# A two-layer perceiver block: three of the opening input transfers are issued from ScalarE's queue

### What is the reference?

```python
Q_char = _linear(char_emb, Wq_c, bq_c)          # tokens
K_sub, V_sub = _linear(ctx, Wk_s, bk_s), _linear(ctx, Wv_s, bv_s)   # context, 4 x 512 x 128
char2sub = einsum('bqk,bkh->bqh', softmax(Q_char @ K_sub.T * scale), V_sub)
Q_sub, K_char, V_char = ...                      # context queries, token keys and values
sub2char = _interp_linear(softmax(Q_sub @ K_char.T * scale) @ V_char, L_char)
gate = sigmoid(concat([char2sub, sub2char]) @ Wg.T + bg)
return gate * char2sub + (1 - gate) * sub2char
```

### What was edited?

Pair, the second half of ctxT and w0 are issued by ScalarE, behind its wait for the constant `half` and ahead of its first activation. The sync queue issues x, head, the first half of ctxT and then ctxN and the rest, and its wait for the first half is gone. Nothing else differs.

```diff
@@ the sync queue
             sp.dma_start(x0[:], A["x"]).then_inc(s["x_in"], 16)
             sp.dma_start(head[:], A["head"]).then_inc(s["head_in"], 16)
-            sp.dma_start(pair[:], A["pair"]).then_inc(s["pair_in"], 16)
-            for h in range(2):
-                half_ctx = slice(h * 2 * NCTX, (h + 1) * 2 * NCTX)
-                sp.dma_start(ctxT[:, half_ctx], A["ctxT"][:, half_ctx]).then_inc(s[f"ctxT{h}_in"], 16)
-            sp.wait_ge(s["ctxT0_in"], 16)
-            sp.dma_start(w0[:, W_VS:W_H], A["w0"]).then_inc(s["w0_in"], 16)
+            sp.dma_start(ctxT[:, 0:2 * NCTX], A["ctxT"][:, 0:2 * NCTX]).then_inc(s["ctxT0_in"], 16)
             sp.dma_start(ctxN[:], A["ctxN"]).then_inc(s["ctxN_in"], 16)
             sp.dma_start(con[:], A["con"]).then_inc(s["con_in"], 16)
@@ ScalarE
             a.wait_ge(s["half"], 1)
+            a.dma_start(pair[:], A["pair"]).then_inc(s["pair_in"], 16)
+            a.dma_start(ctxT[:, 2 * NCTX:], A["ctxT"][:, 2 * NCTX:]).then_inc(s["ctxT1_in"], 16)
+            a.dma_start(w0[:, W_VS:W_H], A["w0"]).then_inc(s["w0_in"], 16)
             a.activation(warm[:], half[:], ACT.Exp)
             a.wait_ge(s["mqk_mm"], 1)
```

### Where does the old version spend its time?

The page is one execution under the profiler, slowest core; times in us unless marked ns, Lnnn a source line. Parts: engine busy times, 40 slices in busy tenths (PEclk is TensorE's granted clock), DMA queues, the critical chain, the costliest instruction groups (busy, mean ns, idle before and its releaser), DMA issues.

```text
span 113.4 us, 2599 instructions
## 1 busy us (share of the span) xinstructions
PE 102.6 (90%) x989; PEld 85.9 (76%) x989; DVE 65.0 (57%) x206; ACT 49.6 (44%) x131; POOL 11.3 (10%) x37
## 2 busy tenths in 40 slices
PE   6999699989899999999999877989969979999991
PEld 6893479668598999999985534647847958899991
DVE  0313625684741766655744949699864594265552
ACT  5010622558462644244670869596800472042220
POOL 2400203401130100000013010101001000100000
PEclk9999999999999999999999999999999999999999
DMA  2777989999999940000000000000000000000000
GB/s 59 192 264 282 391 260 386 420 422 417 412 461 419 400 165 3 0 0 6 0 0 0 0 0 0 6 3 0 6 0 0 0 6 0 0 0 0 6 0 23
DMA packets 3339, 14.20 MB, mean 125 GB/s; under 512 B 504, under 2 KB 1152, under 8 KB 2432
## 3 DMA queue, kind: packets, MB, share of 16 engines
q1 hardware_dynamic: 3328, 14.04, 32.1%
HBM read 13.98 MB, written 0.07 MB: 124 GB/s over the span
## 4 chain that ended last, share of the span: by engine, by line
PE 70%; DVE 12%; DMA 10%; issue 2%; ACT 2%; SPq 1%; POOL 0%; DVEq 0%
PE PS L882 62%; DMA ctxT<-in_ctxT 5%; PE PS L1175 5%; DVE nmx L625 5%; DMA ctxN<-in_ctxN 5%; PE PS L887 1%; PE PS L1062 1%; DVE ex L464 1%; DVE um L483 1%; ACT xe L835 1%; DVE mx L462 1%; DVE ctxT L635 1%; DVE ctxN L635 1%; ACT vb L759 1%; POOL rs L325 0%
## 5 line engine op out<-in xcount | busy, mean ns | idle before, releaser
L882 PE MATMUL PS<-yT,wab 128*128 128x128 f32 x128 | 15.8, 277 | 0.2 <-DVE yT L546 0.2
L882 PEld LDWEIGHTS PS<-yT,wab 128*128 128x128 f32 x128 | 14.9, 192 | 0.4 <-DVE yT L546 0.4
L828 ACT ACTIVATE sa<-PS,head 128x128 f32<-128x128 f32 x32 | 9.2, 367 | 12.2 <-PE PS L882 12.2
L835 ACT ACTIVATE xe<-PS,nmx 128x512 f32<-128x512 f32 x16 | 10.8, 686 | 6.5 <-DVE nmx L625 6.5
L882 PE MATMUL PS<-blank 128*128 128x128 f32 (+1 forms) x69 | 12.1, 313 | 1.0 <-POOL blank L312 1.0
L569 DVE SCALAR_TENSOR_TENSOR hT<-PS,head,sa 128x128 f32<-128x128 f32 x32 | 9.1, 343 | 6.8 <-ACT sa L828 3.7
L1175 PE MATMUL PS<-head,xe 128*128 128x128 f32 x64 | 10.0, 284 | 2.2 <-ACT xe L835 1.4
L1175 PEld LDWEIGHTS PS<-head,xe 128*128 128x128 f32 x64 | 6.8, 141 | 6.7 <-ACT xe L835 4.4
L625 DVE TENSOR_REDUCE nmx<-PS 128x1 f32<-128x512 f32 x16 | 9.9, 684 | 3.3 <-PE PS L882 3.3
L882 PEld LDWEIGHTS PS<-blank 128*128 128x128 f32 (+1 forms) x69 | 10.1, 211 | 2.2 <-POOL blank L312 1.0
L882 PE MATMUL PS<-yT,wgu 128*128 128x128 f32 x72 | 9.5, 278 | 0.2 <-DVE yT L709 0.2
(11 more groups left out here) (213 smaller groups left out, 173.3 us busy)
## 6 DMA issues: line engine op xcount, KB each, us to landing
wab<-in_wab SPq DMA_DIRECT2D x4, 1024.0 KB, 14.0
wgu<-in_wgu SPq DMA_DIRECT2D x1, 2304.0 KB, 24.0
wdn<-in_wdn SPq DMA_DIRECT2D x4, 512.0 KB, 14.8
wdo<-in_wdo SPq DMA_DIRECT2D x1, 1152.0 KB, 26.1
ctxT<-in_ctxT SPq DMA_DIRECT2D x2, 512.0 KB, 6.3
ctxN<-in_ctxN SPq DMA_DIRECT2D x1, 1024.0 KB, 5.5
w<-in_w SPq DMA_DIRECT2D x1, 512.0 KB, 6.0
w<-in_w SPq DMA_DIRECT2D x1, 384.0 KB, 3.1
```

Source lines behind the costliest of these rows:

```text
L828: a.activation(sa[:, n % 4], PS[:, ab_banks(e, f)[0], f * P:(f + 1) * P], ACT.Silu, bias=cv(C_B1A + n)).then_inc(s["sa"], 1)
L835: a.activation(xe[:, n % 3], PS[:, n % NJ, :], ACT.Exp, bias=nmx[:, n:n + 1], accum_out=smx[:, n:n + 1]).then_inc(s["xe"], 1)
L882: return t.matmul(o, lhsT, rhs, start=start, stop=stop, skip_group_check=True)
```

### How long did it take before?

| what | value |
| --- | --- |
| median of 3 runs (lowest, highest) | 116.08 us (115.49, 116.25) |
| the profiled execution's own time | 115.67 us |
| its span in the trace | 113.4 us |
| busy: PE, DVE, ACT, POOL | 102.6, 65.0, 49.6, 11.3 us |
| granted TensorE clock | 1.00 |
| DMA | 14.20 MB in 3339 packets |

### What was predicted before the run?

The prediction took the first 21 us to decide, through a chain of waits over ctxT, the issue of the gate's weights, ctxN, then TensorE without a gap. Sum: 116.08 - 1.04 + 0.35 = 115.4 us, range 114.5 to 116.6.

### What happened to the run time?

Faster: a run takes 1.5% less time than it did.

The changed kernel took 114.28 us (median of 4 runs, 114.17 to 114.45) against 116.16 us (4 runs, 115.49 to 116.43): ratio 0.985, 95% interval 0.980 to 0.989. That is 1.88 us, where 0.7 was forecast and the range ended at 114.5.

The account below looks back on a forecast made before the run.

Parts of the forecast that it names:

- ctxN's wait is what there is to win: At the 32 products with ctxN: with ctxN there in time they end near 13.94 instead of 14.98, 1.04 us less.
- ctxN would be there by 12.8 us: At ctxN's landing: issued at about 2.4 us, the remaining 1.4 MB at 330 GB/s take 4.3 us, landing at about 12.8.
- head would come 0.35 us late beside pair and ctxT: At head's landing, just before 3.89 us: pair and half of ctxT in flight beside it cost 0.35 us.
- the time falls by what the span falls: For the whole kernel: the trace's terms, 1.04 us less and 0.35 more, were taken straight off 116.08 us.
- nothing is left to win at ctxT: At the score products: TensorE is busy until 8.21 us anyway and ctxT's second half is wanted only at 9.29; no gain.

### Why was the prediction wrong: a cost that did not come, and a share of the time outside the span?

**The main cause.** Before, TensorE stood waiting for ctxN, the second copy of the context, because its transfer was issued at 8.40 us, after a hold: the sync queue waited until the first half of ctxT, the first copy, had landed. ctxN came in at 13.86, while its partner p0T (the turned weights of the average) was complete at 13.35. With the change ctxN is issued at 2.09 and lands at 11.9, and p0T decides; the products start at 13.05 instead of 13.90, and all behind them moves by the same 0.85. Eight traces show how rigid it is: in each the span is the start of these products plus 99.5 us.

| kernel | ctxN issued | landed | second copy of p0T starts | products start | span |
| --- | --- | --- | --- | --- | --- |
| before | 8.40 | 13.86 | 12.92 | 13.90 | 113.4 |
| only the table load later | 8.66 | 13.80 | 13.22 | 13.85 | 113.4 |
| two queues, hold kept | 9.06 | 13.91 | 12.83 | 13.95 | 113.5 |
| pair alone moved, hold kept | 7.59 | 12.93 | 12.15 | 12.97 | 112.5 |
| hold alone removed | 3.51 | 12.7 | 12.93 | 13.04 | 112.6 |
| the change, first trace | 2.09 | 11.9 | 12.94 | 13.05 | 112.6 |
| the change, second | 2.09 | 11.9 | 13.85 | 13.97 | 113.5 |
| the change, third | 2.09 | 11.8 | 12.58 | 12.71 | 112.2 |

With the hold the wait for ctxN is there in four traces of four (0.67 to 1.16 us of idle TensorE); without it in none of four. But what pays is that ctxN lands earlier, and the hold is one way to that: with pair alone moved the wait stands, ctxN lands 0.93 us sooner, and the span is as short as the change's first. Over all executions (10 of each kernel, 25 of the kernel before on each chip) the means say:

| kernel | chip | mean time less by | mean span less by | mean time outside the span, and before |
| --- | --- | --- | --- | --- |
| hold alone removed | first | 0.53 us | 0.60 us | 2.21, 2.13 us |
| two queues, hold kept | first | 0.57 | 0.31 | 1.87, 2.13 |
| the change | first | 1.11 | 0.84 | 1.87, 2.13 |
| pair alone moved, hold kept | second | 1.17 | 1.00 | 2.02, 2.19 |
| only the table load later | second | 0.24 | 0.04 | 2.00, 2.19 |
| the change | second | 1.45 | 1.12 | 1.87, 2.19 |

The first two columns of differences are uncertain by 0.4 to 0.7 us (95%), those of the later table load by 1.1. So the change's 0.85 agrees with what all executions show. The share of each of its three moved transfers is not told apart, and moving pair alone, with the hold in place, may be worth nearly as much as the whole.

**That ctxN's wait is what there is to win: right, a little too large.** The forecast took 1.04 us for it, with the products beginning at 12.93 and ending at 13.94. The start and the 1.08 us that the products take give an end at 14.01, so 0.97 would have been its own figure; they began at 13.05 and ran without a break, and the term measured 0.85.

**That ctxN would be there by 12.8 us: right, on the safe side.** It landed at 11.9, since the queues moved 393 to 413 GB/s in the third to fifth of the page's slices after the change, where the forecast took 330. The second queue leaves more room in the traces: 1.1 us between ctxN's landing and its use, against 0.3 with the hold alone removed, where ctxN landed at 12.7 us, the ten spans were never under 112.6, and the kernel measured 1.003 (0.999 to 1.007) of the one before. On the two chips of the experiments the change's spans went down to 112.0 and 111.7, those of the kernel before to 112.4 and 112.0; so ctxN's wait is not the same 0.85 us in every execution. The next to come late are the gate's weights: in one trace of the change TensorE idled 0.42 us for them, until 11.18.

**That head would come 0.35 us late beside pair and ctxT: wrong, and the first of the two steps that failed.** The forecast added 0.35 us for it. The first product with head started at 3.89 us in the kernel before and at 3.90 with the change, and at 4.01 in two more traces of the change; a held kernel with pair alone on ScalarE's queue has 4.05. The cost in the change is 0 to 0.12 us. With that in place of the 0.35 the sum would have been 115.0 to 115.2.

**That the time falls by what the span falls: wrong, and the second.** The sum was taken wholly from the trace and subtracted from the median, which puts the time outside the first and last instruction at no change without a reason. Between the two profiled executions 0.42 us of the 1.22 lay outside the span. Over the experiments, time less span was 1.81 to 1.94 us in all 20 executions of the change and in the kernel with two queues and the hold 1.76 to 1.93, but above 2.14 in 33 of 50 of the kernel before and in 8 of 10 with the hold alone removed: the change has 0.27 and 0.33 us less on the mean. Moving pair alone gave a mean of 2.02, delaying the table load alone 2.00. Every kernel in which it fell does something else on ScalarE in the first microseconds, but which part of that shortens it is not settled.

**What remains of the 1.88 us: in part the draw of a few runs, its share not shown.** The two profiled executions differ by 1.22 us. The other 0.66 is that the one of before lay 0.49 under the median of its four runs and that of the change 0.17 above. Measured again, the change had 0.996 (0.991 to 1.001) and 0.988 (0.984 to 0.993) of the kernel before, and over all executions the medians differ by 1.30 and 1.70 us, the means by 1.11 and 1.45. So the first four runs stand at the high end. Which executions a comparison draws matters here, since the landing of ctxT's last half (9.15 and 8.7 us in two traces of the change) and the moment at which TensorE turns to its faster rate move from one to the next.

**That nothing is left to win at ctxT: wrong, though the sum was spared.** The forecast took 9.29 us as the time at which the second half is wanted; it was the time at which it landed. With both halves there, the four score products (`qpT` against ctxT) run beside one another in 1.07 us in all, as long as two of them took before, so the later half sets their end: 10.35 us before and after. After the change it is the sync queue's half that comes last, at 9.15, and TensorE idles 0.86 us for it. That the first half moved from 8.01 to 9.15 cost nothing for this reason, but there is something to win: in the trace in which the scores began at 8.84, the span was 112.2 us. The Trainium skill (DMA: Bandwidth & Descriptors, Queues, rings and completion order) says that each DMA engine takes turns between the queues that have work for it, a packet of descriptors from each; by that rule half of ctxT on one queue is slowed by what the other queue carries, and the traces agree that it is slowed, though they don't show the turns themselves: issued at 1.62 us both times, the first half landed at 9.04 us where ScalarE's queue carried the other half, pair and the gate's weights beside it and ctxN was held, and at 7.21 where it carried pair alone.

### What carries over to other kernels?

A held transfer is one whose issue waits for another to land. Read it by the margin it leaves at its first use, not by the wait in one trace: issue it early enough that it lands ahead of its partner also when the partner is quick. Where the products that need a transfer run beside one another, only the last half to land counts, and the order of the halves is free. And compare the profiled execution's own time with its span before a sum from the trace is taken off a median: here 0.3 us lay outside, as much as the terms that the forecast argued over.

### What did the runs show of the hardware that was not expected?

TensorE's rate rose at another moment from one trace to the next, without a change in its work: 128x128 products follow one another at 0.43 to 0.44 us and then at 0.22, from about 6 us in one trace of the change and only after 9 in another. In that other the span was 0.9 us longer, and its chain of waits holds nothing but TensorE's own work from head's landing to the scores. The granted clock in the records says 1.00 all through both stretches, so the change of rate has to be read from the distance of the starts. The Trainium skill (TensorE: Matmul & The Clock Gate, What's actually happening) has the engine at 1.2 GHz from a cold start and 2.4 GHz later; the halved distance agrees with that, the granted clock of 1.00 ahead of it doesn't.

The kernel before, with one input queue, had more time outside the first and last instruction (mean 2.13 and 2.19 us, in two clusters near 1.9 and 2.3) than the change with two (1.87, one cluster).

A hold leaves a hole behind it, since nothing moves while the held transfers are issued and start: with two queues and the hold kept a window of one microsecond (length, busy time of PE, PEld, DVE, ACT and POOL, granted clock, DMA share, GB/s) reads

```profile
9.00:10.00 1.00, 0.82 (x8) 0.19 (x8) 0.00 (x0) 0.00 (x0) 0.54 (x1) 1.00 0.00 0
```

and no byte moved from 9 to 10 us.
